# A column tile for each class of pairs in the pairwise-moment kernel

### What does this kernel compute?

```python
def _cin_layer(X, prev_x, W, b):                 # X (512, 32, 64), prev_x (512, h, 64)
    x_i = jnp.einsum('bmd,bhd->bmhd', X, prev_x).reshape(bsz, m * h, d)
    return jnp.einsum('oc,bcd->bod', W, x_i) + b[None, :, None]

e = jnp.stack([tbl_0[ids[:, 0]], ..., tbl_31[ids[:, 31]]], axis=1)   # (512, 32, 64)
prev_x = e
for W, b in ((W0, b0), (W1, b1)):                # W0 (128, 32*32), W1 (128, 32*128)
    x_i = _cin_layer(e, prev_x, W, b)
    cin_outs.append(x_i.sum(axis=2))             # (512, 128) each
    prev_x = x_i
h = jnp.concatenate([*cin_outs, dense_ctx], axis=1)      # (512, 272)
h = jnp.maximum(h @ W_top1 + b_top1, 0.0)        # 512 wide
h = jnp.maximum(h @ W_top2 + b_top2, 0.0)        # 256 wide
y = h @ W_top3                                   # (512, 1)
```

### Which lines change?

The pairs are laid out in 16 blocks of 20 columns (17 products, two plain fields, a one or zero). Four blocks, 80 columns, make one class, and each class gets a column tile of TensorE of its own: a step now has 32 matmuls of 80 columns in place of 8 of 320. The moments thereby come out with 4 classes x 32 fields on the partitions, so that ScalarE's one copy of them (640 numbers a partition, written to `U` in another order) is already the operand of the contraction; `turn`, `T`, `T2`, `GL`, `GG` and the 64 DMAs are gone, and the second moments are read from the same `U`. The contraction has 8 + 69 matmuls a chunk in place of 64 + 8 + 8. The copy of the plain fields into `PP` goes from VectorE to ScalarE (`e_columns`). `D` is laid out with the pair as its outer dimension. The 33 additions of the second `move` half run inside the first chunk, four after each step's products, and the coefficients are transposed from step 9 on. `XG` is doubled, so a chunk's gathers wait only for the transposes of the chunk two before it, and the last chunk's also for the wrapped copy of chunk 1. The network's weights are loaded at the start. The groups of fields of the next chunk are transposed in every second step.

```diff
+NBK = 2 * NS
+BW = HF + 4
+NP = NBK * BW
+NQ = 4
+CW = NP // NQ
+TB = HF + 1
+NT = NBK // NQ * TB
+NN = NT + 1
...
+def coefficient_groups(k):
+
+    if k < DK:
+        return range(0)
+    first = 2 * (k - DK)
+    return range(first, NDT if k == NK - 1 else first + 2)
...
+        U = main[:, U_AT:MAIN_N].rearrange("p (c n h b) -> p c n h b", c=2, h=2, b=BP)
...
+        D = main[:, D_AT:D_AT + NN * P].rearrange("p (n q m) -> p n q m", q=NQ, m=F)
+        coef = sb("coef", [P, NN * H])
+        DT = coef[:, :].rearrange("p (n o) -> p n o", o=H)
+        FX = coef[:, 0:F * NX].rearrange("p (m n) -> p m n", m=F)
...
+        XG = sb("XG", [P, 2, F + 1, DE])
+        WT1, WT1C, WT2 = sb("WT1", [P, 2, F1]), sb("WT1C", [DC, F1]), sb("WT2", [P, 4, F2])
...
-            for c in range(NC):
-                sp.wait_ge(b7_ev, use7["t2", c, NK - 1] + 1)
-                if c:
-                    sp.wait_ge(z0_mm, c)
-                else:
-                    sp.wait_ge(dt_mm, NDT)
-                for q in range(4):
-                    for h in range(2):
-                        for dst, r in ((GL, 0), (GG, F)):
-                            sp.dma_start(
-                                dst[32 * q:32 * q + 32, h, :, :],
-                                T2[64 * h + r:64 * h + r + F, c % 2, 8 * q:8 * q + 8, :],
-                            ).then_inc(g_in, 16)
-                if c == NC - 1:
-
-                    sp.dma_start(WT1, wt1[0:2 * P, :].rearrange("(k p) n -> p k n", p=P)).then_inc(mlp_in, 16)
-                    sp.dma_start(WT1C, wt1[2 * P:, :]).then_inc(mlp_in, 16)
-                    sp.dma_start(WT2, wt2.rearrange("(k p) n -> p k n", p=P)).then_inc(mlp_in, 16)
+            sp.dma_start(WT1[:, :, :], wt1[0:2 * P, :].rearrange("(k p) n -> p k n", p=P)).then_inc(mlp_in, 16)
+            sp.dma_start(WT1C[:, :], wt1[2 * P:, :]).then_inc(mlp_in, 16)
+            sp.dma_start(WT2[:, :, :], wt2.rearrange("(k p) n -> p k n", p=P)).then_inc(mlp_in, 16)
...
-                if c:
-                    pool.wait_ge(wrapped, c)
+                if c >= 2:
+                    pool.wait_ge(wrapped, c - 1)
                 for f in range(F):
                     if c and f % 8 == 0:
                         pool.wait_ge(gathered[f // 8], 128 * c)
-                    if c and f % 4 == 0:
-                        pool.wait_ge(x_mm, NG * (c - 1) + f // 4 + 1)
+                    if c >= 2 and f % 4 == 0:
+                        pool.wait_ge(x_mm, NG * (c - 2) + f // 4 + 1)
...
+            def moves(half):
+
+                yield from move(half, False)
+                dve.wait_ge(moved, 3 - 2 * half)
+                yield from move(half, True)
...
+                v.tensor_copy(XG[:, c % 2, F, :], XG[:, c % 2, 0, :]).then_inc(wrapped, 1)
+
+            dve.wait_ge(v_ev, F + HF)
+            for _ in moves(1):
+                pass
+            wrap_field(0)
...
-                pp = PP[:, n % PPS]
+                pp = PP[:, n % PPS].rearrange("p b (s w) -> p b s w", w=BW)
                 x0 = (c % 2) * xt_n + KB * k * 2 * XW + NS
                 for g in range(2):
                     at = x0 + g * HF
-                    v.tensor_tensor(pp[:, :, g * P:(g + 1) * P].rearrange("p b (s j) -> p b s j", s=NS),
+                    v.tensor_tensor(pp[:, :, g * NS:(g + 1) * NS, 0:HF],
                                     in_main(at, [[2 * XW, KB], [0, NS], [1, HF]]),
                                     in_main(at, [[2 * XW, KB], [2 * g - 1, NS], [1, HF]]), ALU.mult)
-                x = XT[:, c % 2, KB * k:KB * k + KB, NS:NS + F]
-                v.tensor_copy(pp[:, :, CX:NP], x)
-                x = x.rearrange("p b (g m) -> p b g m", g=2)
-                v.tensor_tensor(pp[:, :, CL:CL + 2 * NS].rearrange("p b (g m) -> p b g m", g=2),
+                x = XT[:, c % 2, KB * k:KB * k + KB, NS:NS + F].rearrange("p b (g m) -> p b g m", g=2)
+                v.tensor_tensor(pp[:, :, :, HF].rearrange("p b (g m) -> p b g m", g=2),
                                 x[:, :, :, 0:NS], x[:, :, :, NS:HF], ALU.mult).then_inc(pp_ready, 1)
...
+            rest = moves(0)
+            dve.wait_ge(v_ev, 2 * F)
             for c in range(NC):
                 for k in range(1, NK):
                     products(c, k)
                     if c == 0:
-                        for n in range(3 * k - 3, min(3 * k, NDT)):
+                        for _ in range(4):
+                            next(rest, None)
+                        for n in coefficient_groups(k):
...
-                copy(D[:, m, :], bank[m % 4][:, 0:NL]).then_inc(v_ev, 1)
+                copy(D[:, :, :, m].rearrange("p n q -> p q n"),
+                     bank[m % 4][:, 0:NQ * NN].rearrange("p (q n) -> p q n", q=NQ)).then_inc(v_ev, 1)
...
+            def e_columns(n):
+
+
+                c, k = divmod(n, NK)
+                act.wait_ge(*pair_out["x", c, NG - 1])
+                if n >= PPS:
+                    act.wait_ge(t_mm, n - PPS + 1)
+                copy(PP[:, n % PPS].rearrange("p b (s w) -> p b s w", w=BW)[:, :, :, HF + 1:HF + 3],
+                     XT[:, c % 2, KB * k:KB * k + KB, NS:NS + F].rearrange("p b (s w) -> p b s w", w=2)).then_inc(e_ready, 1)
...
-            def transposed_out(c, k):
-
-
-                n = NK * c + k
-                act.wait_ge(tr_mm, n + 1)
-                if k == 0 and c == 0:
-                    act.wait_ge(moved, 4)
-                if k == 0 and c >= 2:
-                    act.wait_ge(g_in, 256 * (c - 1))
-                src = bank[pair_bank["t", c, k]].rearrange("p (h t i m) -> p h t m i", h=2, t=2, i=KB)
-                for h in range(2):
-                    last = copy(T[:, (c + 1) % 2, :, F * h:F * h + F, KB * k:KB * k + KB], src[:, h])
-                last.then_inc(pair_act, 1)
-                copy(T2[:, c % 2, :, KB * k:KB * k + KB], bank[7][:, 0:P].rearrange("p (i m) -> p m i", i=KB)).then_inc(b7_ev, 1)
...
+                copy(U[:, c % 2, :, :, KB * k:KB * k + KB].rearrange("p n h i -> p h n i"),
+                     psum[:, 2 * (n % 2):2 * (n % 2) + 2, 0:KB * CW].rearrange("p h (i n) -> p h n i", i=KB)).then_inc(u_ev, 1)
...
                 for i in range(KB):
-                    for h in range(2):
-                        lo = BP * h
-                        last = mm(bank[2 * (n % 2) + h][F * i:F * i + F, 0:NP],
-                                  XT[lo:lo + BP, c % 2, KB * k + i, NS:NS + F], PP[lo:lo + BP, n % PPS, i, :], start=True, stop=True)
+                    for q in range(NQ):
+                        for h in range(2):
+                            lo = BP * h
+                            last = mm(bank[2 * (n % 2) + h][F * q:F * q + F, i * CW:i * CW + CW],
+                                      XT[lo:lo + BP, c % 2, KB * k + i, NS:NS + F],
+                                      PP[lo:lo + BP, n % PPS, i, q * CW:q * CW + CW], start=True, stop=True)
                 last.then_inc(t_mm, 1)
...
-            def turn(c, k):
-
-                n = NK * c + k
-                pe.wait_ge(u_ev, n + 1)
-                use = ("t", c, k)
-                pe.wait_ge(*pair_out[pair_before[use]])
-                for i in range(4):
-                    transpose(bank[pair_bank[use]][:, i * P:(i + 1) * P], U[:, n % 2, i * P:(i + 1) * P], ident[:, :])
-                bank7("t2", c, k)
-                transpose(bank[7][:, 0:P], U2[:, n % 2, :], ident[:, :]).then_inc(tr_mm, 1)
...
+                z1, z0 = bank[6][:, 0:P], bank[7][:, 0:P]
+                pe.wait_ge(u_ev, NK * (c + 1))
...
+                for n in range(8):
+                    mm(z0, W0Z[:, n, :], U[:, c % 2, n // 2 * BW + TB + n % 2].rearrange("p h b -> p (h b)"),
+                       start=n == 0, stop=n == 7)
+                    yield
+                for n in range(NN):
+                    if c == 0 and n % 4 == 0:
+                        pe.wait_ge(*pair_out["d", 0, n // 4])
+                    at = n // TB * BW + n % TB if n < NT else BW - 1
+                    last = mm(z1, DT[:, n, :], U[:, c % 2, at].rearrange("p h b -> p (h b)"), start=n == 0, stop=n == NN - 1)
+                    if n == NN - 1:
+                        last.then_inc(z_mm, 1)
...
             for c in range(NC):
                 last_chunk = contract(c - 1) if c else iter(())
                 for k in range(NK):
                     moments(c, k)
-                    next(last_chunk, None)
-                    next(last_chunk, None)
-                    mine = range(3 * k, 3 * k + 3) if c == 0 and 3 * k < NDT else ()
-                    for n in mine[:1]:
-                        coefficients(n)
-                    if k:
-                        turn(c, k - 1)
-                    for n in mine[1:]:
-                        coefficients(n)
-                    next(last_chunk, None)
-                    next(last_chunk, None)
-                    if c < NC - 1 and XK <= k < XK + NG:
-                        x_group(c + 1, k - XK)
```

(162 more changed lines are left out.)

119 lines of the change are left out of this document (40 added, 79 removed).

### Where does the old version spend its time?

One profiled execution on the slowest core, in us unless ns is written; L12 is line 12 of the kernel. 1 busy time (PEld: TensorE's weight loads), 2 busy tenths in 40 slices (PEclk: granted clock), 3 DMA queues, 4 the chain that ended last, 5 costly groups with the idle time before them and its releaser, 6 DMA issues.

```text
span 395.4 us, 6021 instructions
## 1 busy us (share of the span) xinstructions
PE 278.7 (70%) x2356; PEld 189.5 (48%) x2356; DVE 132.9 (34%) x350; ACT 162.9 (41%) x471; POOL 131.0 (33%) x134
## 2 busy tenths in 40 slices
PE   1842399365017794504799852879999999999996
PEld 0611187233005452103477511576777877799632
DVE  1000008973004791003565310056652766300010
ACT  1510178612004593004468400346788476730101
POOL 5777300787770017765200675740000000000000
PEclk9975599958556997556699975789999999999999
DMA  7411000011110001110220111103000130014200
GB/s 222 149 26 26 15 2 0 7 21 25 27 27 3 2 5 25 26 27 15 66 56 2 21 24 23 24 18 87 23 2 2 36 75 2 2 28 125 67 0 0
DMA packets 10366, 13.14 MB, mean 33 GB/s; under 512 B 4161, under 2 KB 5313, under 8 KB 10338
## 3 DMA queue, kind: packets, MB, share of 16 engines
q1 hardware_dynamic: 5058, 8.23, 7.3%
q0 software_dynamic: 4096, 4.20, 5.4%
q10 hardware_dynamic: 1184, 0.32, 0.4%
HBM read 8.54 MB, written 0.00 MB: 22 GB/s over the span
## 4 chain that ended last, share of the span: by engine, by line
PE 55%; another core or an unknown queue 22%; DVE 8%; ACT 7%; issue 6%; DMA 2%; SPq 0%
PE psum L530 16%; PE psum L507 10%; PE psum L458 8%; PE psum L518 6%; DVE main L275 5%; ACT main L349 4%; PE psum L467 3%; ACT U L349 3%; PE psum L535 2%; PE psum L548 2%; PE psum L592 2%; DMA main<-in_w1t 2%; PE psum L486 2%; PE psum L520 1%
## 5 line engine op out<-in xcount | busy, mean ns | idle before, releaser
L231 POOL DMA_INDIRECT XG<-in_tbl,idx x128 | 130.3, 1018 | 132.6 <-DVE XG L281 56.0
L349 ACT ACTIVATE main<-psum 128x256 f32<-128x256 f32 (+5 forms) x324 | 104.5, 372 | 100.0 <-remote 55.5
L311 DVE TENSOR_TENSOR PP<-main 128x512 f32<-128x512 f32 x128 | 82.7, 687 | 53.1 <-PE psum L507 36.2
L530 PE MATMUL psum<-main,DT 128*128 128x128 f32 x512 | 81.4, 292 | 5.6 <-issue 5.6
L530 PEld LDWEIGHTS psum<-main,DT 128*128 128x128 f32 x512 | 67.3, 197 | 34.3 <-issue 34.3
L349 ACT ACTIVATE U<-psum 128x512 f32<-128x512 f32 (+1 forms) x129 | 49.6, 436 | 82.1 <-remote 44.1
L507 PE MATMUL psum<-PP,main 64*32 64x320 f32 x1024 | 63.3, 483 | 13.7 <-DVE PP L317 9.2
L518 PE MATMUL psum<-ident,U 128*128 128x128 f32 x256 | 41.8, 289 | 27.7 <-ACT main L349 26.1
L518 PEld LDWEIGHTS psum<-ident,U 128*128 128x128 f32 x256 | 31.5, 149 | 34.7 <-issue 33.4
L458 PE MATMUL psum<-ZT,main 128*128 128x256 f32 x64 | 24.4, 530 | 28.8 <-issue 17.7
L275 DVE TENSOR_TENSOR main<-main 128x240 f32<-128x240 f32 (+15 forms) x62 | 18.8, 385 | 46.8 <-ACT main L349 46.8
(11 more groups left out here) (45 smaller groups left out, 129.7 us busy)
## 6 DMA issues: line engine op xcount, KB each, us to landing
main<-in_w1t SPq DMA_DIRECT2D x4, 512.0 KB, 6.5
XG<-in_tbl,idx POOLq DMA_INDIRECT x128
GL<-main SPq DMA_DIRECT2D x32, 64.0 KB, 2.0
GG<-main SPq DMA_DIRECT2D x32, 64.0 KB, 2.0
main<-in_wt SPq DMA_DIRECT2D x2, 512.0 KB, 4.1
W0Z<-in_w0z SPq DMA_DIRECT2D x1, 512.0 KB
GG<-in_near_a ACTq DMA_DIRECT2D x1, 136.0 KB
GG<-in_near_b ACTq DMA_DIRECT2D x1, 136.0 KB
```

Of the source, the lines that this page charges most:

```text
L231: pool.indirect_dma_start(out=XG[:, f, :], out_offset=None, in_=tables[f], in_offset=bass.IndirectOffsetOnAxis(ap=idx[:, c, f:f + 1], axis=0),
L311: v.tensor_tensor(pp[:, :, g * P:(g + 1) * P].rearrange("p b (s j) -> p b s j", s=NS), in_main(at, [[2 * XW, KB], [0, NS], [1, HF]]), in_m ...
L349: return a.activation(dst, src, ACT.Copy)
L530: mm(z, DT[:, m, t, :], T[:, (c + 1) % 2, t].rearrange("p (h m) b -> p h m b", h=2)[:, :, m, :], start=m == 0 and t == 0, stop=False)
```

### How fast was the old version?

| kernel before | value |
|---|---|
| time, median of 3 runs | 399.63 us (397.85 to 402.49) |
| the profiled execution: its own time / its span | 397.23 us / 395.4 us |
| mean granted TensorE clock | 0.836 |
| PE busy (matmuls and transposes) | 278.7 us, 70% of the span, 2356 instructions |
| ACT busy | 162.9 us, 41% |
| DVE busy | 132.9 us, 34% |
| POOL busy (issue of the gathers) | 131.0 us, 33% |

### Faster or slower?

New time over old: 1.0116, so slower.

The changed kernel takes 407.87 us in the median of 10 runs (402.08 to 416.14), the kernel before 399.62 us in 10 runs of its own. The ratio is 1.0116, with a 95% interval of 1.0074 to 1.0158: about 1% slower, where 7% faster was forecast. The ratio leaves out five runs of the changed kernel that fell into a slower state of the chip (410 to 416 us); the others took 402.08 to 405.66 us. The profiled execution took 405.42 us, its span is 403.6 us, against 395.4 us before. They are 8.2 us apart, where 1.2% is 4.6 us; the spans of the kernel before lie between 393.8 and 401.0 us from run to run, so a difference of two spans is good to a few us.

The account below looks back on a forecast made before the run. TensorE bounds undisturbed steps; beside gathers every engine crawls. Gains of 24 us (steps), about 9 us (foldings) and about 2 us (end) make 35 us, less 6 us for gathers: 29 us, so 370 us, range 345 to 395 us.

Parts of the forecast that it names:

- gathers: Second chunk's gathers falling on the making of the coefficients, and four times as many moment instructions beside gathers: 6 us lost.
- the foldings and the first chunk: Second half of the foldings, 9.1 us, leaves the serial stretch; VectorE loses a copy per first-chunk step; about 9 us won.
- the last three chunks and the end: Three chunks of 16 steps, each 0.5 us shorter, 24 us; last transposes before the final contraction, about 2 us more.
- the crawl: While GpSimd issues gathers every engine crawls: 135 PE instructions in 40 us, against 562 in 47 us without gathers.
- The step: Undisturbed 2.33 us step of later chunks: transposes removed, moment matmuls from 0.70 to about 0.9 us; about 0.5 us shorter.
- the five transposes: Transposes removed from each step: four take 0.60 us, so five about 0.7 us.
- The way to the other side: Small moment matmuls take 1.75 us instead of 0.70 us a step: about 412 us; chance of over 1% slower 0.11.

### Why the forecast of 370 us was wrong

The forecast was 29 us faster; by the profiled spans the kernel became 8.2 us slower (395.4 to 403.6 us). The 37 us between them lie in three terms: gathers 20.3 us instead of 6 us (14 us), the foldings and the first chunk 6.9 us lost instead of 9 us won (16 us), the last three chunks and the end 18.9 us won instead of 26 us (7 us).

The cause of the measured outcome: **while GpSimd issues gathers, TensorE gets its instructions a few at a time, and the change gives it four times as many for the moments.** With the gathers of all but the first chunk left out, the changed kernel had a span of 292.6 us and the kernel before 304.7 us: without them the change is 12.1 us faster. Those 96 gathers then cost 111.0 us in the changed kernel and 90.7 us before. The 20.3 us between are more than the rest of the change wins. In the kernel before, with nothing changed but each moment matmul of 320 columns cut into four of 80, the span was 423.8 us, 28.4 us longer; about 7.8 us of that are what the small matmuls cost in undisturbed chunks (2.6 us measured in the last one, taken for three), and 20.6 us are gathers become dearer. By the ratios of repeated runs the two numbers are 17 and 18 us. So the cut into small matmuls alone is enough to make the gathers dearer by as much as the change did. A lower clock does not make the difference: from the kernel without later gathers to the one with them TensorE's busy time grows by 26.1 us before (252.6 to 278.7 us) and by 25.4 us in the changed kernel (230.1 to 255.5 us), while the time in which it executes nothing grows by 64.6 and 85.6 us.

1. *What bounds the kernel, and what the gathers cost.* The forecast said that TensorE is the limit of an undisturbed step and that beside gathers every engine crawls. Both are right. But I used the crawl only to say that the number of gathers stays, and put 6 us against the change for both its effects, the gathers moved under the coefficients and the four times as many moment instructions. This is the step that turned the sign: it measured 20.3 us, and with 6 us the kernel would have been 6 us faster. The profile before had a rough price: TensorE executed 135 instructions in 40 us of gathers. At that pace, 0.30 us each, a step of the kernel before (16 moment matmuls, 5 transposes, 8 of the contraction) takes 8.6 us and a step of the new layout (64 and 8) 21 us. 96 gathers, one each 1.25 us, are 120 us; they let 14 old steps of 2.33 us pass or 5.6 new ones of 1.93 us, and so cost 87 us before and 109 us after. This is an estimate made afterwards, and that it comes so near to 90.7 and 111.0 us is in part luck: the pace is not fixed (50 instructions in 28 us in the changed kernel, 279 in 40 us in the kernel before with the moment matmuls cut).

2. *The step.* The forecast took 0.5 us off each undisturbed step: 0.7 us of transposes removed, less 0.2 us for smaller matmuls. Nearly right: 2.33 us became 1.93 us, a gain of 0.40 us. The matmuls cost 0.14 us more (0.70 to 0.84 us), less than estimated; the mis-sized term is the five transposes. In the last chunk of the kernel before they begin at 332.86 us and what follows them begins 0.54 us later, at 333.40 us; the 0.60 us that a row gives for four of them overlaps with its neighbours:

```profile
333.40 0.61 PE L530 MATMUL psum<-main,DT 128*128 128x128 f32 x4
```

Over the last three chunks and the end, 26 us were forecast, and 18.9 us measured with later gathers left out (3.6 + 6.2 + 9.1).

3. *The foldings moved into the first chunk.* The forecast was that the second half of the foldings, 9 us, leaves the serial stretch and costs nothing in the first chunk. This is the term that was off by most, and wrong in sign: 6.9 us were lost (start -3.5 us, first chunk +10.4 us, both without later gathers). Before the first chunk, ScalarE's copies of the fields, which used to run beside the foldings, became the limit: VectorE waits 4.49 us for them. Inside the chunk VectorE was no idle engine: four additions make a step 2.60 us, and the transposes of the coefficients, held back to step 9 until the foldings are done, form a chain of TensorE and VectorE by themselves, with 4.1 us a step.

4. *Gathers under the making of the coefficients.* The fact was foreseen, its size was not: TensorE executes 16 instructions in 48 us, and the first chunk starts at 117.5 us instead of 80.3 us. But the place is not what decides in the changed kernel. With the old waits of the gathers put back, it started its first chunk at 76.0 us and yet had a span of 403.8 us, with gathers that cost 111.2 us. In the kernel before, the doubled buffer alone did cost 9.5 us (404.9 us). So the two causes do not add: 9.5 us and 20.6 us apart, 20.3 us together. One common reading holds both: gathers cost only what of their time finds no work that can go on beside them, and with four times the instructions there is hardly any left. That reading is argued from the sums, not isolated.

5. *The way to the other side.* The forecast named the small matmuls as its strongest rival, but as a fixed cost in undisturbed steps: moment matmuls of 1.75 us a step would give 412 us. They took 0.84 us. That the time came near to those 412 us is luck: the right suspect was priced in the wrong stretch.

### What carries over to other kernels?

Price a change of the instruction count in each stretch by itself: in undisturbed stretches four times as many matmuls for the same columns cost 0.14 us a step, and beside a GpSimd that issues indirect gathers they cost about 20 us in the kernel. Where engines crawl beside gathers, count instructions and not busy time. That fewer and larger matmuls would make gathers cheaper follows from this, but no run here tried fewer than the kernel before had. Work that moves from a serial stretch onto an engine inside a loop is won only if that engine is not the loop's limit there, and only if nothing else then limits the stretch that it left.

### What did the runs show of the hardware?

Engines stand idle beside gathers although what they wait for in the program is done. In the changed kernel, between 42 and 90 us, ScalarE's copies come 5.6 us apart, though TensorE has ended the matmul that the second one reads some 4 us earlier (timeline; GpSimd issues a gather each 1.25 us):

```profile
50.75 0.95 POOL L203 DMA_INDIRECT XG<-in_tbl,idx  x1 [0.30 <-issue]
51.38 0.38 ACT L330 ACTIVATE coef<-psum 128x256 f32<-128x256 f32 x1 [5.23 <-remote]
...
56.97 0.38 ACT L330 ACTIVATE coef<-psum 128x256 f32<-128x256 f32 x1 [5.21 <-remote]
```

The DMA engines are busy for only 0.12 of that stretch. The Trainium skill, "Runtime: NRT & Kernel Launch", section "Instruction fetch mechanics", says that the sequencers stream their instructions in blocks and that this is mostly hidden. In stretches without gathers the trace agrees (1126 matmuls in 31 us). Beside gathers something is not hidden (50 in 28 us); whether it is this fetching, and through which path the gathers hold it up, no run here shows.

It also works the other way round: some gathers hang while VectorE is busy without a pause. In the changed kernel, in the stretch of the foldings, one took 9.60 us in place of 0.95 us; its neighbours beside the same kind of work did not. In the kernel before two took 3.97 and 4.41 us beside the foldings.

```profile
121.39 0.96 POOL L203 DMA_INDIRECT XG<-in_tbl,idx  x1 [0.30 <-issue]
122.66 9.60 POOL L203 DMA_INDIRECT XG<-in_tbl,idx  x1 [0.30 <-issue]
132.57 1.17 POOL L203 DMA_INDIRECT XG<-in_tbl,idx  x1 [0.30 <-issue]
```

While that gather hangs, none follows it, and TensorE executes 321 instructions in 9 us; a little later, with 9 gathers in 10 us, it executes 19 (windows of the changed kernel, columns as above):

```profile
123.00:132.00 9.00, 7.60 (x321) 5.78 (x321) 8.97 (x26) 6.41 (x14) 9.00 (x1) 0.73 0.04 7
144.00:154.00 10.00, 2.92 (x19) 1.17 (x19) 0.00 (x0) 0.00 (x0) 7.56 (x9) 0.50 0.13 26
```

So in these stretches it is not a busy GpSimd that starves TensorE (it is busy for all of the 9 us), but gathers that follow one another.

The Trainium skill, "SBUF — State Buffer", section "SBUF: two separate sides", describes a port pair that VectorE and GpSimd share as an exclusive lock, held for a whole instruction. No VectorE instruction of this stretch is longer than about 0.7 us, so one lock does not make 9.60 us; many in a row might, but no run here isolates the port.
